# Dense stages in two parts, and the gather of early source rows moved beside the second

## What was changed

The stages after RWKV run twice, first over tiles 0 to 47, then over 48 to 127. The sort key gets the source's part as its highest bit, so the first 90112 edges (704 columns of 128, 11 chunks) have early sources as long as there are enough of them. Every node now has two ranges of edges: 256 pivot rows, 256 key blocks, 256 scattered columns and 256 final gathers. The searches (12 rounds through two buffers) all run in part one. The 704 early gathers are issued after part one's table rows are stored, and each chunk is spilled to DRAM and loaded back later. The scatters come behind the early gathers. The remaining 1344 gathers follow when part two is done. FFN1 runs eight rounds ahead of the first chunk, then one a chunk. The diff is cut to these parts; the bodies of the dense stages change only in their ranges and buffers.

```diff
@@ -31,6 +31,11 @@
 ROW=24
 KBIAS=0x20000000
 LOC=11; XL=7
+NV=2*NT; CA=704; NCA=CA//CW; PA=P*CA; CB=RC-CA
+PARTS=((0,48),(48,128))
+NORMS=(((0,24),(24,48)),((48,88),(88,128)))
+SPANS=((0,CA,0,CA),(CA,RC,PA,CB))
+FFN1_AT=[list(range(8))]+[[i] for i in range(8,GI)]+[[] for _ in range(NCH-9)]
...
+        axs=bump(AX0,W0); land=[axs([RC]),axs([RC])]
+        axs=bump(AX0,W0); early_b=[axs([CW,ROW]),axs([CW,ROW])]
...
+            for part,(t0,t1) in enumerate(PARTS):
+                k0,k1=t0//8,t1//8; b0,b1=k0//2,k1//2
...
+                ended(sp,GL,G_STEPS,k1)
+                for l in range(2): sp.wait_ge(s_xst[l],16*k1); sp.wait_ge(s_tst[l],16*k1)
+                if part==0:
+                    sp.wait_ge(s_eps,1)
+                    with nc.allow_non_contiguous_dma(reason="node order"):
+                        sp.dma_start(ep_d[1:NV*P+1].rearrange("(t q) -> q t",q=P),endp).then_inc(s_ep,16)
...
-            for j in range(NCH):
-                for i in range(FPC*j,min(FPC*j+FPC,GI)):
+            def early_load(j): sp.dma_start(late_b[j%2],early3[:,j*CW:(j+1)*CW,:]).then_inc(s_al[j%2],16)
+            early_load(0); early_load(1)
+            def ffn1_moves(j):
+                for i in FFN1_AT[j]:
                     if i+1<GI: y_load(i+1)
                     y_store(i)
+            ffn1_moves(0)
+            sp.wait_ge(s_ads,16*NV)
+            for c0,c1,p0,n in SPANS: sp.dma_start(adx[:,c0:c1,:],pcf(ad_e[p0:p0+P*n])).then_inc(s_adl,16)
+            for j in range(NCH):
+                if j: ffn1_moves(j)
                 sp.wait_ge(s_sum,j+1)
-                sp.dma_start(sums3[:,j*CW:(j+1)*CW,:],rch[:,j%NB,:,:]).then_inc(s_sst[j%NB],16)
+                if j<NCA:
+                    sp.dma_start(sumsA[:,j*CW:(j+1)*CW,:],late_b[j%2]).then_inc(s_ast[j%2],16)
+                    if j+2<NCA:
+                        sp.wait_ge(s_ast[j%2],16*(j//2+1)); early_load(j+2)
+                else:
+                    jb=j-NCA
+                    sp.dma_start(sumsB[:,jb*CW:(jb+1)*CW,:],rch[:,jb%NB,:,:]).then_inc(s_sst[jb%NB],16)
...
-            G.memset(zfill,0.0).then_inc(s_zf,1)
             pool.wait_ge(s_i2,1)
-            for t in range(NT):
-                G.indirect_dma_start(out=land2[:,t,:],out_offset=None,in_=piv_d,in_offset=bass.IndirectOffsetOnAxis(ap=idx1[:,t:t+1],axis=0)).then_inc(s_l2,16)
-            pool.wait_ge(s_i2,2)
-            for t in range(NT):
-                G.indirect_dma_start(out=land3[:,t,:],out_offset=None,in_=keysb,in_offset=bass.IndirectOffsetOnAxis(ap=idx2[:,t:t+1],axis=0)).then_inc(s_l3,16)
-            pool.wait_ge(s_gi,1); pool.wait_ge(s_zs,16)
-            for i in range(GI):
-                for l in range(2):
-                    need(pool,GL[l],G_STEPS,i,"dve:rd")
-                    for t in range((i*2+l)*4,(i*2+l)*4+4):
-                        G.indirect_dma_start(out=ad_e,out_offset=bass.IndirectOffsetOnAxis(ap=sidx[:,t:t+1],axis=0),
+            for r in range(12):
+                if r>=2: pool.wait_ge(s_lu,r-1)
+                if r<4:
+                    rows=land[r%2].rearrange("p (t w) -> p t w",w=32)
+                    for u in range(64):
+                        t=64*r+u
+                        G.indirect_dma_start(out=rows[:,u,:],out_offset=None,in_=piv_d,in_offset=bass.IndirectOffsetOnAxis(ap=idx1[:,t:t+1],axis=0)).then_inc(s_ln[r%2],16)
+                else:
+                    rows=land[r%2].rearrange("p (t w) -> p t w",w=64)
+                    for u in range(32):
+                        t=32*(r-4)+u
+                        G.indirect_dma_start(out=rows[:,u,:],out_offset=None,in_=keysb,in_offset=bass.IndirectOffsetOnAxis(ap=idx2[:,t:t+1],axis=0)).then_inc(s_ln[r%2],16)
+            pool.wait_ge(s_gx,1)
+            stored=pool.value_load(glim[0:1,0:1],min_val=16*PARTS[0][1]//8,max_val=16*GI)
+            for l in range(2):
+                pool.wait_ge(s_tst[l],stored)
+                lk(G.tensor_tensor(spare[:,:],spare[:,:],spare[:,:],ALU.add))
+            pool.wait_ge(s_lu,12)
+            def spill(j):
+                pool.wait_ge(s_ga[j%2],16*CW*(j//2+1))
+                G.dma_start(early3[:,j*CW:(j+1)*CW,:],early_b[j%2]).then_inc(s_spl[j%2],16)
+            for j in range(NCA):
+                if j>=2: pool.wait_ge(s_spl[j%2],16*(j//2))
+                for c in range(CW):
+                    G.indirect_dma_start(out=early_b[j%2][:,c,:],out_offset=None,in_=tbl,
+                        in_offset=bass.IndirectOffsetOnAxis(ap=gidx[:,j*CW+c:j*CW+c+1],axis=0)).then_inc(s_ga[j%2],16)
+                if j: spill(j-1)
+            spill(NCA-1)
+            pool.wait_ge(s_gi,1); pool.wait_ge(s_zs,32)
+            for t0,t1 in PARTS:
+                ended(pool,GL,G_STEPS,t1//8)
+                for h in range(2):
+                    for t in range(t0,t1):
+                        G.indirect_dma_start(out=ad_e,out_offset=bass.IndirectOffsetOnAxis(ap=sidx[:,h*NT+t:h*NT+t+1],axis=0),
                             in_=nodeG[:,t,20:24],in_offset=None,bounds_check=NE-1,oob_is_err=False).then_inc(s_ads,16)
-            ended(pool,GL,G_STEPS,GI)
             for l in range(2): pool.wait_ge(s_tst[l],16*GI)
-            G.indirect_dma_start(out=dst0,out_offset=None,in_=tbl,in_offset=bass.IndirectOffsetOnAxis(ap=didx[:,0:1],axis=0)).then_inc(s_d0,16)
-            for j in range(NCH):
+            for h in range(2): G.indirect_dma_start(out=dst0[:,h,:],out_offset=None,in_=tbl,in_offset=bass.IndirectOffsetOnAxis(ap=didx[:,h:h+1],axis=0)).then_inc(s_d0,16)
+            for j in range(NCH-NCA):
                 if j>=NB: pool.wait_ge(s_sst[j%NB],16*(j//NB))
                 for c in range(CW):
                     G.indirect_dma_start(out=rch[:,j%NB,c,:],out_offset=None,in_=tbl,
-                        in_offset=bass.IndirectOffsetOnAxis(ap=gidx[:,j*CW+c:j*CW+c+1],axis=0)).then_inc(s_gat[j%NB],16)
-            for k in range(NB): pool.wait_ge(s_sst[k],16*len(range(k,NCH,NB)))
-            G.indirect_dma_start(out=fixr,out_offset=None,in_=sums_d,in_offset=bass.IndirectOffsetOnAxis(ap=fidx[:,0:1],axis=0)).then_inc(s_fg,16)
+                        in_offset=bass.IndirectOffsetOnAxis(ap=gidx[:,CA+j*CW+c:CA+j*CW+c+1],axis=0)).then_inc(s_gat[j%NB],16)
+            for b in range(2): pool.wait_ge(s_ast[b],16*len(range(b,NCA,2)))
+            for k in range(NB): pool.wait_ge(s_sst[k],16*len(range(k,NCH-NCA,NB)))
+            for h in range(2): G.indirect_dma_start(out=fixr[:,h,:],out_offset=None,in_=sums_d,in_offset=bass.IndirectOffsetOnAxis(ap=fidx[:,h:h+1],axis=0)).then_inc(s_fg,16)
             pool.wait_ge(s_fw2,1)
...
+            for h in range(2): G.indirect_dma_start(out=sums_d,out_offset=bass.IndirectOffsetOnAxis(ap=fidx[:,h:h+1],axis=0),in_=fixr[:,h,:],in_offset=None).then_inc(s_fs,16)
+            pool.wait_ge(s_fs,32)
             for t in range(NT):
-                G.indirect_dma_start(out=ends[:,t,:],out_offset=None,in_=sums_d,in_offset=bass.IndirectOffsetOnAxis(ap=eidx[:,t:t+1],axis=0)).then_inc(s_eg[t//GT],16)
+                for h,at in ((0,ends),(1,ends2)):
+                    G.indirect_dma_start(out=at[:,t,:],out_offset=None,in_=sums_d,in_offset=bass.IndirectOffsetOnAxis(ap=eidx[:,h*NT+t:h*NT+t+1],axis=0)).then_inc(s_eg[t//GT],16)
 
         @block.tensor
         def _(pe):
...
+            for part,(t0,t1) in enumerate(PARTS):
+                xn,xTa=xnp[part],xTp[part]; k0,k1=t0//8,t1//8
+                half=lambda g: [c for c,(a,b) in enumerate(NORMS[part]) if a<=8*g<b][0]
+                def turned(g):
+                    pe.wait_ge(s_xn,2*part+half(g)+1)
+                    if g>=k0+2: pe.wait_ge(s_xs,g-1)
+                    for u in range(4): r=nc.tensor.transpose(PS[g%2][:,u*P:(u+1)*P],xn[:,8*g+2*u:8*g+2*u+2,:].rearrange("p a d -> p (a d)"),ident[:,:])
+                    r.then_inc(s_xt,1)
+                def logits(g):
...
+            for part,(t0,t1) in enumerate(PARTS):
+                xn,xTa=xnp[part],xTp[part]; k0,k1=t0//8,t1//8
+                norm_act(part); norm_act(part)
...
 
             for j in range(NCH):
-                for i in range(FPC*j,min(FPC*j+FPC,GI)):
+                for i in FFN1_AT[j]:
                     for u in range(4):
...
                 n[0]+=1; ins.then_inc(s_v,1); dve.wait_ge(s_v,n[0])
             dve.wait_ge(s_const,1)
             V.tensor_copy(rowp_f[:,:],rowp_i[:,:])
-            lk(V.tensor_scalar(thr[:,:],thr[:,:],14,KBIAS,ALU.logical_shift_left,ALU.bitwise_or))
...
+            lk(V.tensor_scalar(dst_i,src_i,float(M-P*PARTS[0][1]),None,ALU.add))
+            lk(V.tensor_scalar(dst_i,dst_i,14,28,ALU.logical_shift_right,ALU.logical_shift_left))
+            lk(V.tensor_tensor(kint,kint,dst_i,ALU.bitwise_or))
...
-            NET=network(); at=[0]; hold=[0.0]; src=[0]; PASS=8
+            NET=network(); at=[0]; hold=[0.0]; src=[0]; PASS=16
...
-            ITER_US=104.0; ROUND_US=26.0
+            ITER_US=90.0; ROUND_US=26.0
...
+            def keys_apart():
```

(178 more changed lines are left out.)

686 lines of the change are left out of this document (303 added, 383 removed).

## What the kernel has to compute

```python
h = _L0_tok_ref(x, ...)                                   # (64, 256, 64)
h = h + _L0_attn_ref(_layernorm(h), ...)                  # RWKV
h = h + _L0_ffn_ref(_layernorm(h), ...)                   # top 2 of 8 experts, hidden 128
h = h + _L1_attn_ref(_layernorm(h), ...)                  # 8 heads of 8, windows of 64 tokens
h = h + _L1_ffn_ref(_layernorm(h), ..., edge_index)

def _L1_ffn_ref(x, W_gat, att_src, att_dst, b_gat, ln_gamma, ln_beta, W1, b1, W2, b2, edge_index):
    h = (x_flat @ W_gat).reshape(M, 4, 4)
    loops = jnp.arange(M, dtype=edge_index.dtype)
    src = jnp.concatenate([edge_index[0], loops]); dst = jnp.concatenate([edge_index[1], loops])
    a_src = (h * att_src).sum(-1); a_dst = (h * att_dst).sum(-1)
    e = jax.nn.leaky_relu(a_src[src] + a_dst[dst], negative_slope=0.2)
    e_max = jax.ops.segment_max(e, dst, num_segments=M)
    ee = jnp.exp(e - e_max[dst])
    denom = jax.ops.segment_sum(ee, dst, num_segments=M)
    alpha = ee / (denom[dst] + 1e-16)
    agg = jax.ops.segment_sum(h[src] * alpha[:, :, None], dst, num_segments=M).reshape(M, 16) + b_gat
    scores = _layernorm(agg, ln_gamma, ln_beta).reshape(M, 4, 4).mean(1)
    topk_s, topk_i = jax.lax.top_k(scores, 2); w = jax.nn.softmax(topk_s, axis=-1)
    for ei in range(4):
        g = jnp.where(topk_i == ei, w, 0.0).sum(-1)
        out = out + g[..., None] * (gelu(x @ W1[ei] + b1[ei]) @ W2[ei] + b2[ei])
```

## The kernel as it stood

| | before |
|---|---|
| median of 3 runs | 6684.4 us |
| profiled execution | 6676.41 us, span 6674.7 us |
| busy: PE, PEld, DVE, ACT, POOL | 2582.8, 1914.7, 2382.6, 1199.4, 2647.8 us |
| GpSimd idle up to the end of RWKV | 1518.7 us |
| mean granted TensorE clock | 0.647 of full speed |
| DMA | 29 GB/s over the span |

### Its profile

How to read it: one execution, slowest core, us unless ns; L and a number is a source line. 1 busy time by engine, 2 the same in 40 slices (tenths; PEclk the granted TensorE clock), 3 DMA queues, 4 the chain that set the end, 5 groups by cost and what they waited for, 6 DMA issues and landing times.

```text
span 6674.7 us, 72121 instructions
## 1 busy us (share of the span) xinstructions
PE 2582.8 (39%) x27595; PEld 1914.7 (29%) x28587; DVE 2382.6 (36%) x5304; ACT 1199.4 (18%) x2679; POOL 2647.8 (40%) x2591
## 2 busy tenths in 40 slices
PE   5776777771498753765315454400000000000000
PEld 4665666661322542654203232200000000000000
DVE  7755565567145752771001121211111111111127
ACT  3233333331154431441001010100000000000000
POOL 0000000004400024005664646477777777777660
PEclk8887898885599876885555555555555555555555
DMA  0022222221153000031101111111111110111113
GB/s 27 8 31 33 34 34 30 34 33 16 12 123 82 0 10 15 0 26 26 47 12 46 30 44 31 37 24 19 18 18 18 18 18 13 18 18 18 29 15 107
DMA packets 298413, 196.23 MB, mean 29 GB/s; under 512 B 175469, under 2 KB 262430, under 8 KB 295774
## 3 DMA queue, kind: packets, MB, share of 16 engines
q1 hardware_dynamic: 211230, 150.02, 11.2%
q0 software_dynamic: 82016, 33.49, 5.0%
q10 hardware_dynamic: 4896, 8.92, 0.5%
HBM read 119.54 MB, written 72.71 MB: 29 GB/s over the span
## 4 chain that ended last, share of the span: by engine, by line
PE 28%; issue 26%; another core or an unknown queue 17%; DVE 16%; POOL 8%; ACT 4%; DMA 1%; SPq 0%; ACTq 0%; DVEq 0%; POOLq 0%
PE bank L393 28%; POOL arena L381 8%; DVE arena L1176 1%; DVE arena L1181 1%; DVE arena L1241 1%; ACT arena L840 1%; DVE arena L941 1%; DVE arena L940 1%; DVE arena L1328 1%; DVE arena L1051 1%; DVE ln_stat L1053 1%; DVE ln_stat L1050 1%; DVE arena L945 0%; DVE arena L936 0%
## 5 line engine op out<-in xcount | busy, mean ns | idle before, releaser
L393 PE MATMUL bank<-arena 64*64 64x64 f32 (+13 forms) x25478 | 2295.4, 290 | 1345.3 <-issue 507.8
L381 POOL DMA_INDIRECT arena<-node_table,arena x2048 | 2121.3, 1036 | 916.3 <-issue 628.8
L393 PEld LDWEIGHTS bank<-arena 64*64 64x64 f32 (+5 forms) x25478 | 1562.4, 162 | 1478.3 <-issue 869.4
L703 PE MATMUL bank<-ident,arena 128*20 128x128 f32 x3 | 0.8, 407 | 1994.9 <-remote 1994.9
L361 POOL MEMSET arena<- 128x512 f32 x1 | 0.5, 529 | 1518.7 <-DVE h_res L1035 1518.7
L703 PEld LDWEIGHTS bank<-ident,arena 128*20 128x20 f32 x3 | 0.3, 112 | 1995.1 <-remote 1995.0
L1226 DVE COPY arena<-arena 128x4 f32<-128x4 f32 x32 | 5.6, 174 | 1317.9 <-DMA arena<-node_table,arena 1317.5
L367 POOL DMA_INDIRECT arena<-sorted_keys,key_block_idx x128 | 120.7, 943 | 698.8 <-DVE key_block_idx L1133 657.1
L1214 DVE TENSOR_TENSOR arena<-bank,arena 128x512 f32<-128x512 f32 x64 | 43.6, 691 | 954.8 <-remote 667.7
L393 PE MATMUL bank<-ident,arena 128*128 128x128 f32 (+2 forms) x2048 | 293.6, 314 | 233.0 <-ACT arena L811 79.6
L842 ACT ACTIVATE arena<-arena 128x512 f32<-128x512 f32 x32 | 20.1, 629 | 2018.4 <-issue 1125.2
(11 more groups left out here) (351 smaller groups left out, 2862.7 us busy)
## 6 DMA issues: line engine op xcount, KB each, us to landing
arena<-expert_gates SPq DMA_DIRECT2D x64, 512.0 KB, 9.2
arena<-node_table,arena POOLq DMA_INDIRECT x2048
sums_sorted<-arena SPq DMA_DIRECT2D x32, 768.0 KB
expert_out<-arena SPq DMA_DIRECT2D x64, 256.0 KB
arena<-expert_out SPq DMA_DIRECT2D x16, 1024.0 KB, 5.4
sort_exchange<-arena SPq DMA_DIRECT2D x14, 1024.0 KB, 3.9
arena<-in_x_dram ACTq DMA_DIRECT2D x34, 256.0 KB, 4.3
edge_dst_terms<-arena SPq DMA_DIRECT2D x1, 4096.0 KB, 20.9
```

The costliest lines, as they stand in the source:

```text
L381: G.indirect_dma_start(out=rch[:,j%NB,c,:],out_offset=None,in_=tbl, in_offset=bass.IndirectOffsetOnAxis(ap=gidx[:,j*CW+c:j*CW+c+1],axis=0) ...
L393: mm=lambda o,a,b,st=True,sp_=True: nc.tensor.matmul(o,a,b,start=st,stop=sp_,skip_group_check=True)
```

## On the chip

Slower: a run takes 13.6% more time than it did.

The changed kernel takes 7583.8 us (median of 8 runs, 7576.4 to 7591.8) against 6679.5 us before in the same series (8 runs): 1.136 times as long, 95% interval 1.134 to 1.137, so 904 us slower. The forecast was 7000 us.

A forecast was written before the change was run, and what follows sets the result against it. After RWKV the kernel waits by turns for GpSimd's indirect DMAs and TensorE. Terms 1560, 1000, 895, 600, 203, 1800, 350 and 590 give about 7000 us, slower by 5%; range 6550 to 7350.

The forecast's parts named there:

- Gathers and dense work hardly overlap: Beside GpSimd's gathers: the gathers keep their pace and TensorE stands; 24 attention matmuls in 60 us against 707 without gathers.
- The written-out logits manage 126 matmuls in 60 us; the norms and part of the first FFN will be hidden: Part two beside the early gathers: written-out code manages 126 matmuls; only norms and part of the first FFN are hidden.
- 600 us for the attention and the GAT behind the early gathers: Part two's attention and GAT, with 96 scatters, run behind the early gathers: 600 us.
- 704 gathers in 895 us: The 704 early gathers, issued after part one, take 895 us, at 1.27 us each.
- Part one in 1000 us: Part one: 512 search gathers, 650 us, plus about 350 us of dense work that waits; 1000 us.
- RWKV to 1560 us: Start of the kernel: RWKV with a longer search ends at 1560 us.
- 1344 gathers and a stall of 350 us, together 2150: Late source gathers: 1344 at 1.34 us, 1800 us; some 350 us stall as VectorE is held and full buffers stop GpSimd.
- The end, 590 us: From the last gather to the end: 590 us, against 396 before, with the finals and wider node work.
- 11 (the scatters): The 160 scatters of part two, bare on the path: 203 us.
- The rival: Part two runs near its own pace beside the gathers, which are then free; kernel near 6200 us; chance of faster 0.22.

The follow-up runs named there:

- SyncE's rows of the same size: The changed kernel with SyncE's queue also loading 256 blocks of 128 consecutive 96-byte rows during part two's attention; 7574.8 us (one run).

## Afterwards

### Why the prediction had the side right and the size wrong

**The main cause.** While GpSimd issues indirect DMAs one behind the other, TensorE all but stands: it executes one instruction every 1.40 us, so 36 matmuls and 36 weight loads in 100 us, against 422 matmuls of the first FFN or 1149 of the attention in 100 us without gathers. The change is built on hiding 704 gathers beside part two, and pays for it with 512 more indirect DMAs. The hiding gives 162 us: with the early gathers put behind part two the kernel took 7745.7 us, with them beside it 7583.8. The 512 cost 699 us: the kernel before with its own searches, scatters and final gathers issued twice took 7384.2 us. It depends on the kind of DMA: with plain DMAs of as many consecutive rows in place of the 704 gathers the kernel took 6738.9 us (one run), 845 less, and TensorE ran beside them at its full pace.

**Where the 904 us lie.** By the profiles, the late source gathers start 1496 us later (4738 against 3242), the stretch of source gathers is 735 us shorter (2302 against 3036), and from the last one to the end it takes 147 us more (544 against 397), for the doubled final gathers. In the first sum, 384 added searches and scatters make 521 us (the same number added to the kernel before did that), the 704 early gathers 966 us (bare, behind part two), and the overlap gives back 155. Some 164 us remain, 16 of them a later first search index; the rest, by argument, is waiting between the twelve search rounds and stages cut in two. No run separates them.

**"Gathers and dense work hardly overlap."** Right, and it decided the side. Before the change 24 matmuls of the attention in 60 us beside gathers already showed it.

**"The written-out logits manage 126 matmuls in 60 us; the norms and part of the first FFN will be hidden", so 600 us for the attention and the GAT behind the early gathers.** This step failed, and it is the largest miss. The 126 were read as a pace; some 70 of them were done in the first 10 us, just behind a norm, and 58 in the 50 us after that. In the steady state written-out code is held like a loop, to one instruction per 1.40 us, and the whole window of the early gathers got through the norms, the gates and next to nothing of the FFN. The sum had no term for the rest of the FFN. It took 189 us bare (3709 to 3898, 734 matmuls), and the attention and the GAT with the 96 scatters another 626 us (to 4524), so 815 where I had put 600. The 600 was near for what it named; the FFN, put at nothing, is what was missing.

**704 gathers in 895 us.** Mis-sized by 86: they took 981. I had taken 1.27 us each from the final gathers. That held for the first 290 or so (79 in 100 us from 3000 us on); from about 3110 us on GpSimd idles 0.46 us between two, not 0.30, so 1.40 each. With TensorE idle it was the same (72 in 100 us), so the overlap did not slow them; why the gap is longer stays open.

**Part one in 1000 us.** Mis-sized by 124: the first search gather starts at 1603 and the first early gather at 2727 us. The 512 searches took 656 us, as forecast; GpSimd's waits were 467 instead of some 350: 335 us for VectorE between search rounds (225.1 and 109.9) and 131.5 for the stores of part one's table rows.

**RWKV to 1560 us** was 43 short: the first search gather starts at 1603.

**1344 gathers and a stall of 350 us, together 2150.** They took 2302. The stall was there, and longer, 455.9 us in one piece: three full buffers wait while FFN1, eight rounds ahead of the first chunk, holds VectorE. Here I had treated FFN1's cost as given. It is not: with FFN1 two rounds to a chunk behind the early chunks the kernel took 7372.9 us, 211 less. So 211 of the 904 us were the order of FFN1, a choice that the split of the edges did not force.

**The end, 590 us,** was 544. The errors are 43 + 124 + 86 + 215 + 11 (the scatters) + 152 − 46, together 585 us, which leads from the 6998 us that the terms summed to, to the span of 7583. Nearly all have one sign. That gathers and TensorE's work exclude each other was right, and the side with it; the range, to 7350, was too narrow for terms that nearly all came out short together.

**The rival** said that part two might run at its own pace beside the gathers. It fell for indirect DMAs; with plain DMAs of consecutive rows it came true.

### What to carry to other kernels

Before work is moved beside a stream of indirect DMAs, look at TensorE's starts in a stretch where both are on. If it is down to one instruction per 1.40 us with no releaser, the two share the time: here each added indirect DMA cost 1.37 us, though half of the 512 were put beside dense work. Then price a change by the number of indirect DMAs that it adds. Count such a pace well behind the last wait, since the first tens of instructions behind one go at full speed and make it look better. Beside the gathers put what runs on VectorE or ScalarE: in the kernel before, the norms' operations on VectorE took the same 4.42 us with gathers beside them and without, and FFN1's activations on ScalarE 678 to 696 ns, beside gathers and in GpSimd's stalls. No run here tries a kernel laid out by that advice. Do not line up a whole stage ahead of the consumer of a gather ring: one long stall has TensorE alone, many short ones let both get on.

### What the hardware showed

Beside back-to-back indirect DMAs of GpSimd TensorE starts one instruction, weight load or matmul, every 1.40 us, with an idle time that no semaphore explains. The gathers do not set the step: it is 1.40 us where they come every 1.25 us and where they come every 1.40. TensorE does not set theirs either (72 in 100 us with TensorE idle). Where both take 1.40 us they keep 0.48 us apart, so one thing behind both may pace them; that is not shown. The DMA engines' load is not the reason (0.11 busy beside the gathers, 0.85 beside the plain DMAs with TensorE at full pace), nor are SyncE's rows of the same size. Which part of an indirect DMA does it, GpSimd's work on it or the scattered addresses, stays open; nothing here looked inside one.

The Trainium skill, page "SBUF — State Buffer", section "SBUF: two separate sides", says that within the engine side only the port pair of VectorE and GpSimd causes contention and that TensorE never waits on anyone. That is said of SBUF's ports, and these traces can't tell whether a port is involved. Taken to mean that TensorE is safe beside GpSimd's DMAs it is against the measurement, 36 matmuls in 100 us where 422 or 1149 were done without them, and the measurement decides.

TensorE's granted clock is at 0.50 of full speed (1.2 GHz) in the stretches beside the gathers and at 1.00 (2.4 GHz) at 3800 and 4200 us, where it is busy 96 and 87% of the time. The clock is not what makes it stand: a matmul at the lower level lasts 0.37 us in a slot of 2.80, and 36 matmuls and 36 weight loads behind a wait, from 3112.66 us on, took 5 us at the same level. Nor does a busy TensorE always have the higher level: beside the source chunks FFN1 keeps it busy 97.55% of the time, at 0.50.
